# Expert weight chunks issued one tile later, x^T fetched during the last expert tile, V' copied behind the down halves

### What does this kernel compute?

```python
xn = _layernorm(x, axis=-1)
x = x + _L0_attn_ref(xn, ...) + _L0_ffn_ref(xn, ...)
# attention: one head of width 2048
qkv = jnp.einsum('bsh,oh->bso', xn, w_qkv) + b_qkv
scores = jnp.einsum('bqh,bkh->bqk', q, k) / scaling
context = jnp.einsum('bqk,bkh->bqh', jax.nn.softmax(scores), v)
attn = jnp.einsum('bsh,oh->bso', context, w_out) + b_out
# ffn: RMSNorm, then 8 experts of width 1024, the top 2 for each token, and a shared expert
h = _rmsnorm(xn, rms_weight)
probs = jax.nn.softmax(h @ router_w);  topv, topi = jax.lax.top_k(probs, 2)
eo_e = (silu(h @ w_gate[e]) * (h @ w_up[e])) @ w_down[e]
ffn = sum over the two experts of weight * eo_e + silu(h @ sw_gate) * (h @ sw_up) @ sw_down
```

### Which lines change?

Four things change. The table of gathers compares a tile's place with the smaller of `ntt` and c + 1, where it was the smaller of `ntt` and c. The last tile TL reads slot 1 by a fixed address, its waits on the chunks count one gather less, and tile TL - 1 issues no gathers into slot 0. x^T is fetched back into slot 0 after a wait that counts the gathers up to tile TL - 2. The copy of V' is issued behind the down halves of tile TL, where it was issued ahead of them.

```diff
@@ gate_up(i)
-                if i >= TS:
+                if TS <= i < TL:
                     te.reg_load(slot_reg, slo[0:1, i - TS:i - TS + 1])
...
                             elif i > TS:
-                                te.wait_ge(s_ld[c], 32 * (i - TS))
+                                te.wait_ge(s_ld[c], 32 * (i - TS) - (16 if i == TL else 0))
...
-                            if i < TS:
+                            if i < TS or i == TL:
                                 w = gc[c][:, 32768 + o:32768 + o + 512]
@@ tables()
                 for c in range(4):
-                    ve.tensor_scalar(mc[:, :], ntt[:, :], float(c), None, op0=ALU.min)
+                    ve.tensor_scalar(mc[:, :], ntt[:, :], float(c + 1), None, op0=ALU.min)
                     ve.drain()
                     ve.tensor_tensor(mc[:, :], mc[:, :], it[:, :], op=ALU.is_equal)
@@ GpSimd, for i in range(TS, TL + 1)
+                    if i < TL - 1:
+                        chunk(i, c, 0)
                     if i < TL:
-                        chunk(i, c, 0)
                         chunk(i, c, 1)
-                if i == TL:
-                    for b in range(NBK - 3, NBK):
-                        gp.wait_ge(s_st[EV[b]], st_need(b))
-                    for c in range(4):
-                        gp.dma_start(out=vv[:, c * 8192:(c + 1) * 8192],
-                                     in_=d_V[:, 4 * c:4 * c + 4, :].rearrange("p t d -> p (t d)")
-                                     ).then_inc(s_vv, 16)
                 dn_half(i, 0)
                 dn_half(i, 1)
+            for b in range(NBK - 3, NBK):
+                gp.wait_ge(s_st[EV[b]], st_need(b))
+            for c in range(4):
+                gp.dma_start(out=vv[:, c * 8192:(c + 1) * 8192],
+                             in_=d_V[:, 4 * c:4 * c + 4, :].rearrange("p t d -> p (t d)")
+                             ).then_inc(s_vv, 16)
@@ SyncE, before the fetch of x^T
             sp.wait_ge(s_umm, 2 * TL)
             sp.wait_ge(s_xs, 16 * 4)
             for c in range(4):
-                sp.wait_ge(s_ld[c], 32 * NS - 32)
+                sp.wait_ge(s_ld[c], 32 * NS - 64)
             for c in range(4):
                 sp.dma_start(out=xT[c][:, :], in_=d_xT[c, :, :]).then_inc(s_xr[c], 16)
```

### What does the profiler show before the change?

The page is one execution under the profiler, slowest core; times in us unless marked ns, Lnnn a source line. Parts: engine busy times, 40 slices in busy tenths (PEclk is TensorE's granted clock), DMA queues, the critical chain, the costliest instruction groups (busy, mean ns, idle before and its releaser), DMA issues.

```text
span 2935.5 us, 37836 instructions; the slowest of 8 cores (2902.7 to 2935.5 us)
## 1 busy us (share of the span) xinstructions
PE 2619.8 (89%) x13515; PEld 1215.9 (41%) x13515; DVE 659.6 (22%) x1082; ACT 372.8 (13%) x424; POOL 557.4 (19%) x556
## 2 busy tenths in 40 slices
PE   5699999599669999499999889998899997999999
PEld 1244444244324444244444344444444443444444
DVE  0235410113001221021211111111111211454455
ACT  0144510000000000000011111111111111000000
POOL 1000000002110000000024344444444441110110
PEclk8799999899779999699999999999999998999999
DMA  9697899979989778889757886776887328877876
GB/s 128 134 222 191 222 164 114 137 124 123 89 139 228 156 111 148 124 120 127 134 134 149 196 204 145 181 159 160 209 208 148 130 80 277 253 221 224 243 216 208
DMA packets 339513, 490.21 MB, mean 167 GB/s; under 512 B 222592, under 2 KB 263696, under 8 KB 319632
## 3 DMA queue, kind: packets, MB, share of 16 engines
q0 software_dynamic: 130384, 243.08, 45.1%
q1 hardware_dynamic: 161824, 128.31, 24.8%
q10 hardware_dynamic: 47136, 116.41, 13.2%
HBM read 1763.57 MB, written 158.38 MB: 655 GB/s over the span
## 4 chain that ended last, share of the span: by engine, by line
PE 65%; DMA 19%; another core or an unknown queue 7%; SPq 6%; issue 1%; POOL 1%; ACT 0%; DVE 0%; ACTq 0%; DVEq 0%; POOLq 0%
PE psA L439 20%; PE psA L376 10%; PE psB L376 10%; PE psB L473 9%; PE psB L511 8%; PE psA L497 7%; DMA gc<-w_gate,gidx 7%; DMA gc<-w_up,gidx 4%; SPq L1170 3%; DMA ysh_d<-yb 3%; DMA woT<-wor 2%; DMA dn<-wd_d,didx 1%; DMA wor<-w_out 1%; DMA wT<-W_d 1%
## 5 line engine op out<-in xcount | busy, mean ns | idle before, releaser
L439 PE MATMUL psA<-gc,tokT 128*128 (+1 forms) x3520 | 807.4, 387 | 111.0 <-DMA gc<-w_gate,gidx 48.9
L439 PEld LDWEIGHTS psA<-gc,tokT 128*128 128x128 bf16 x3520 | 347.3, 99 | 540.1 <-issue 162.7
L473 PE MATMUL psB<-dn,hT 128*128 128x512 bf16 x1760 | 390.8, 380 | 8.4 <-DMA dn<-wd_d,didx 8.4
L767 DVE TENSOR_TENSOR hb<-sil,psA 128x512 bf16<-128x512 bf16 x110 | 70.7, 683 | 889.6 <-PE psA L439 889.6
L473 PEld LDWEIGHTS psB<-dn,hT 128*128 128x128 bf16 x1760 | 172.5, 98 | 217.9 <-issue 11.4
L497 PE MATMUL psA<-xT,tokT 128*128 128x512 bf16 x1024 | 227.8, 384 | 7.3 <-DMA xT<-xT_d 7.3
L511 PE MATMUL psB<-vv,PT 128*128 128x512 bf16 x1024 | 223.5, 379 | 0.0
L775 DVE COPY yb<-psB 128x512 f32<-128x512 f32 x220 | 151.5, 691 | 249.2 <-PE psB L473 195.6
L930 ACT ACTIVATE sil<-psA 128x512 bf16<-128x512 f32 x110 | 59.7, 594 | 1144.0 <-PE psA L439 1074.0
L1067 POOL DMA_INDIRECT gc<-w_gate,gidx x152 | 150.3, 989 | 205.9 <-PE psA L439 174.4
L1067 POOL DMA_INDIRECT gc<-w_up,gidx x152 | 150.3, 989 | 180.4 <-PE psA L439 152.0
(11 more groups left out here) (161 smaller groups left out, 1620.4 us busy)
## 6 DMA issues: line engine op xcount, KB each, us to landing
y_d<-yb ACTq DMA_DIRECT2D x78, 512.0 KB
wd_d<-w_down POOLq DMA_DIRECT2D x16, 2048.0 KB, 40.6
xch<-x SPq DMA_DIRECT2D x16, 1024.0 KB, 7.2
ysh_d<-yb ACTq DMA_DIRECT2D x32, 512.0 KB
pre<-x SPq DMA_DIRECT2D x16, 1024.0 KB, 6.7
ysh<-ysh_d SPq DMA_DIRECT2D x16, 1024.0 KB, 7.9
out<-pre ACTq DMA_DIRECT2D x64, 256.0 KB, 9.5
lu<-w_qkv POOLq DMA_DIRECT2D x7, 2048.0 KB, 40.9
```

The lines of the kernel that those rows point to most:

```text
L439: last = te.matmul(bank(psA, 2 * part + n), tokT[i % 3][:, k * 128:(k + 1) * 128], w, start=(k == 0), stop=(k == 15))
L473: last = te.matmul(bank(psB, c), hT[i % 2][:, k * 128:(k + 1) * 128], dn[:, o:o + 512], start=(k == 0), stop=(k == 7))
L767: ve.tensor_mul(hb[i % 2][:, n * 512:(n + 1) * 512], sil[:, n * 512:(n + 1) * 512], bank(psA, 2 + n)).then_inc(s_h, 1)
```

### How long did it take before?

| what | value |
|---|---|
| time, median of 3 runs | 2954.01 us (2934.4 to 2963.59) |
| the profiled execution, its own time | 2937.1 us |
| its span on the slowest core (core 0) | 2935.5 us |
| spans of the 8 cores | 2902.7 to 2935.5 us |
| PE busy | 2619.8 us (89%) |
| DVE, POOL, ACT busy | 659.6, 557.4, 372.8 us |
| mean granted TensorE clock, core 0 | 0.946 |
| L439 (gate and up matmuls) busy | 807.4 us, idle before it 111.0 us |
| L473 (down matmuls) busy | 390.8 us, idle before it 8.4 us |
| L497 (scores) busy | 227.8 us, idle before it 7.3 us |

### What happened to the run time?

Slower: a run takes 1.5% more time than it did.

The change makes the kernel slower. It took 2992.6 us (median of 6 runs, 2982.03 to 3006.5), and the ratio to the kernel before is 1.0148, with a 95% interval of 1.0081 to 1.0214.

What follows compares the result with a forecast made beforehand. It took TensorE, standing still where chunks land late, as the bound. Some 22 us lost among the expert tiles less 18 us gained at their end gave 4 us slower: 2958 us, 8 times in 10 between 2925 and 2990 us.

Steps and rivals of the forecast that it cites:

- The bound: Expert tiles and attention: TensorE sets the pace and stands still where a chunk lands late; gate waits sum to 48.9 us.
- The gain at the end: End of the expert tiles: waits of 7.31 us (x^T) and 8.41 us (down halves) go, matmuls return 3 to 5; 18 us gained.
- The two collisions: Expert tiles: chunk 0 behind the down halves waits 9 us; chunk 3 behind chunk 2 in four-tile experts waits 10 to 12 us.
- the balance: Expert tiles: new waits against the present wait at an expert's start, some 22 us lost over seven experts.
- the five-tile term: Expert tiles: an expert longer than four tiles loses nothing to 3 us.
- the four-tile term: Expert tiles: each expert of four tiles loses 6 us.
- Against it goes the present wait at the start of an expert: Start of each expert: the present wait, chunk 0 following the previous expert's chunk 3, offsets the new waits; no separate size given.
- The other side: Expert tiles: down halves land fast, most experts have five tiles, nearly all 48.9 us goes too; about 2895 us; faster by over 1%: 0.17.

Runs made afterwards that it cites:

- the end changes alone: Kernel after with the old table of gathers; fixed place of the last tile, earlier x^T and later V' stay: 2928.9 us, ratio 0.9953 to the kernel before.
- no down refills: Expert 0's down weights stay for all tiles, against the kernel after and the one with the end changes alone: 2934.28 and 2956.8 us, one run each.

### Why was the prediction right and wrong?

The main cause of the slower time: with every chunk issued one tile later, chunk 0 of the next expert's weights is issued 8 us behind the first and 5 us behind the second half of the down weights, on the same queue, and the next tile can't start until it has landed. On core 0 it took 23.7 to 25.8 us (counted from the second of the tile's two gathers), where a tile leaves it 18 us, at six of the seven experts that have a successor. TensorE's waits for chunk 0 grew from 23.3 to 64.3 us on the mean of the cores. With chunk 0 alone put back to the expert's first tile, and chunks 1 to 3 still delayed, the expert stage fell from 990.5 to 938.8 us (before: 936.0 us), and the kernel was no slower than before (ratio 0.9990, 0.9934 to 1.0046).

The prediction was 2958 us, no change, between 2925 and 2990 us. Measured were 2992.6 us, ratio 1.0148. Point by point:

**The bound.** It said that TensorE sets the pace and stands still only where a chunk lands late. That holds. The matmuls of the gate and up parts took 807.4 us before and 809.6 us after (on the slowest core of each), and the waits for chunks grew by 51.0 us on the mean of the cores while the expert stage grew by 54.5 us. The matmuls right behind a wait were slower (9.28 us for 32 of them, 7.07 us elsewhere), which no term of the prediction covered.

**The gain at the end.** It counted 18 us for the waits on x^T and on the down halves (its terms, 7.31, 8.41 and 3 to 5 us, add up to 18.7 to 20.7). The stretch from the last gate and up matmul to the first product with V' fell from 66.9 to 49.1 us, so 17.7 us, and with the end changes alone the kernel took 2928.9 us, 0.5% less than before (ratio 0.9953, 0.9914 to 0.9991). Not counted were 4.1 us in attention, 414.2 to 418.3 us, from waits for the transposed probabilities in its first tiles; they appear with the end changes alone (418.3 us) and not with the later chunks alone (414.2 us).

**The two collisions.** It foresaw both: chunk 0 behind the down halves with about 27 us and a wait of 9 us, and chunk 3 behind chunk 2 in an expert of four tiles with a wait of 10 to 12 us. On core 0, 25.79 and 29.73 us were measured around the first change of experts, with waits of 9.58 and 11.62 us. On the mean of all cases each of the two cost 9.2 us. A chunk behind another load begins late instead of sharing with it: in the kernel before, a chunk alone took 18.06 us and one issued some 10 us behind another 27.81 us, and the one ahead took 18.4 us, as if nothing followed it. This agrees with the Trainium skill, which says on the page "DMA: Bandwidth & Descriptors", section "Two DMAs through the same engine are not ordered", that within one queue of a DMA engine descriptors start in order (though pipelined).

**The step that failed** is the balance: "I estimate 6 us lost for each four-tile expert and nothing to 3 us for a longer one, over seven experts some 22 us". Measured are 13.0 us for an expert of four tiles (100.8 to 113.8 us) and 2.6 us for one of five (122.8 to 125.4 us). With 3.5 of each on the mean core that is 3.5 x 13.0 + 3.5 x 2.6 = 54.6 us, against 54.5 us read from the stage itself. The collisions and the five-tile term were right, and the four-tile term was sized at less than half.

The prediction's own waits contradicted its sum: seven waits of 9 us for chunk 0 and 3.5 of 11 us for chunk 3 make 101.5 us, the kernel before had 61.6 us of such waits (50.8 and 10.8), and the difference of 40 us is nearer to the measured 51.0 us than the 22 us that went into the sum. Those new waits came out as said: 64.3 us for chunk 0 and 35.7 us for chunk 3, 100.0 us in all. What failed is the term "Against it goes the present wait at the start of an expert": it gave back too much. The waits for chunks 0 and 1, the gate waits, didn't fall at all, they rose from 50.8 to 69.8 us. The prediction also put most of the gate waits of before down to chunk 0 behind chunk 3. On core 0, the one it read, that is 28.5 of 48.9 us, but on the mean of the cores it is 23.3 us, and 27.5 us were waits for chunk 1, which then was the chunk behind the down halves.

**Which collision mattered.** The prediction gave the larger part of an expert of four tiles to chunk 3 (10 to 12 us against 9 us). The runs turn this round. Chunk 3 behind chunk 2 takes the place of chunk 0 behind chunk 3, which the kernel before already had, so that with no down refills in either kernel issuing the chunks one tile later cost 17.6 us in all. Chunk 0 behind the down halves is closer to them than chunk 1 was, and waits for it are more than twice as long (64.3 us for 27.5 us): with the refills there the later chunks cost 54.2 us.

**The other side.** The strongest way to be wrong was named as a faster kernel, 2895 us, with down halves that land fast and mostly experts of five tiles. Half of the experts with a successor had four tiles (28 of 56 over the cores), and chunk 0 did wait for the down halves. The opposite happened, and the chance given to slower by over 1%, 0.20, was too small for a sum that rested on an estimate of what the old waits would give back.

### What carries over to other kernels?

When loads are moved to other moments on a queue where one load takes nearly as long as a tile (18 of 22 us here), write down for each load what stands ahead of it and how long it has until its use, before and after, and add the waits of each list by itself; the difference of the two sums is the change, and a guess at "what is given back" is not. In such a stream the moment that must stay free is the one behind another consumer's load: one chunk out of four, placed 8 us behind the down halves, made nearly all of a loss of 54.5 us. Changes that act in different stages are worth timing apart: here a gain of 0.5% and a loss of 2.7%, each measured alone, went out together.

### What did the runs show of the hardware that was not expected?

A gather whose indices are all out of bounds moves nothing, but isn't always done at once. On core 5 of the kernel after, the down matmuls behind the last expert tile's gate and up waited for such a gather of the down weights, 24.95 us after its issue, while x^T was being fetched on another queue. One tile earlier the same gather, as empty, had landed 3.7 us after its issue. That the fetch of x^T delays it was not tried. The chain of that core, and its timeline:

```profile
2503.86 24.95 DMA dn<-wd_d,didx
```

```profile
2520.73 5.23 PE L473 MATMUL psB<-dn,hT 128*128 128x512 bf16 x16 [3.38 <-DMA dn<-wd_d,didx]
2529.06 3.61 PE L473 MATMUL psB<-dn,hT 128*128 128x512 bf16 x16 [3.10 <-DMA dn<-wd_d,didx]
...
2639.40 15.98 PE L511 MATMUL psB<-vv,PT 128*128 128x512 bf16 x64 [10.35 <-DMA PT<-Pb]
```

The last of these lines is the wait in attention that the change brought. The transposing transfer of the probabilities took 30.50 us there by the chain. Which of the moved transfers delays it was not tried.

The pieces of V' went out later and took less time: 16.2 us in the median from issue to landing after, against 33.4 us when they shared the queues with x^T, whose own pieces took 18.6 us after and 25.0 us before (core 0).
